# Gate rows and expert biases as full bf16 products with stacked terms, graph weights in two blocks, fewer dummy products, last unit in two banks

## The edit

The gate's rows and the biases become full 128-line bf16 operands in both expert layers. Six terms of eight lines are stacked (TERMS names the part of the row and the part of the bias of each); the second layer's rows are split into three bf16 parts by ScalarE and VectorE, and lines without a term are zero. The biases of both layers are split together. The graph network's second weights get a transfer of their own ahead of the other small inputs. Ten of the 34 dummy products go, all tables of places are new (their beginnings are shown), the last unit's second half is written to another bank and signalled by itself, and the last store is issued by ScalarE.

```diff
-ROWS = 32
 LAG = 2
 WARM = 20
 PARTS = 3
-IDLE = (8, 8, 6, 4, 4, 4)
+CONSTS = 3
+TERMS = ((0, 0), (0, 1), (0, 2), (1, 0), (1, 1), (2, 0))
+IDLE = (8, 8, 4, 4)
 BIAS_AT = (4, 6)
 UNITS = E + 1
 PHASES = 2 * GROUPS
 for p in range(PHASES):
     at = BIAS_AT[p // GROUPS]
     UNIT_LIST += [(p, e) for e in range(at)] + [(p, None)] + [(p, e) for e in range(at, E)]
+LAST_UNIT = len(UNIT_LIST) - 1
...
-SMALL = {"g0_w2": (2, P), "g0_b2": (P,), "gate_w": (2, E), "gate_b": (E,), "rank": (E,), "e0_b1": (C0,)}
-MIDDLE = {"e_b2": (2, P), "part_rows": (PARTS,), "hi_rows": (1,), "fuse_w": (5,), "slot_group": (5,), "slot_token": (2, P)}
+MIDDLE = {"e_b2": (2, P), "part_rows": (PARTS,), "fuse_w": (5,), "slot_group": (5,), "slot_token": (2, P)}
...
-    ("x1b", 0, -1), ("x1", 0, -1), ("agg0", 2, -1), ("agg0", 3, -1), ("idle", 3, -1), ("idle", 4, -1),
-    ("hid0", 1, -1), ("xt", 0, -1), ("idle", 5, -1), ("x1", 1, -1), ("score", 0, -1), ("hid0", 2, 2), ("x1", 2, 8),
-    ("xt", 1, 14), ("hid0", 3, 14), ("rows", 0, 16), ("score", 1, 22), ("xt", 2, 23), ("x1", 3, 32), ("score", 2, 43),
-    ("rows", 1, 46), ("block_turn", 0, 63), ("xt", 3, 66), ("block_tok", 0, 67), ("score", 3, 74), ("agg1", 0, 79),
-    ("rows", 2, 79), ("rows", 3, 83), ("xt", 4, 86), ("hid1a", 0, 87), ("hid1b", 0, 88), ("score", 4, 91),
-    ("supp_t", 0, 98), ("supp", 0, 100), ("conv", 0, 103), ("fuse", 0, 108), ("xt", 5, 120), ("score", 5, 124),
-    ("xt", 6, 124), ("score", 6, 135), ("xt", 7, 142), ("rows", 4, 142), ("rows", 5, 152), ("score", 7, 160),
-    ("rows", 6, 169), ("rows", 7, 188),
+    ("x1", 0, -1), ("x1b", 0, -1), ("agg0", 2, -1), ("agg0", 3, -1), ("idle", 3, -1), ("hid0", 1, -1), ("xt", 0, -1),
+    ("x1", 1, -1), ("score", 0, 0), ("hid0", 2, 4), ("x1", 2, 7), ("hid0", 3, 11), ("xt", 1, 14), ("score", 1, 19),
+    ("rows", 0, 19), ("x1", 3, 26), ("xt", 2, 27), ("rows", 1, 36), ("score", 2, 50), ("block_turn", 0, 56),
+    ("xt", 3, 56), ("block_tok", 0, 59), ("score", 3, 64), ("rows", 2, 72), ("agg1", 0, 79), ("rows", 3, 84),
...
-    ("gate_w", 0, -1), ("agg0", 0, -1), ("hid0", 0, -1), ("split", 0, -1), ("agg0", 1, -1), ("split", 1, -1),
-    ("identb", 0, -1), ("agg0", 2, -1), ("agg0", 3, -1), ("hid0", 1, -1), ("xt", 0, -1), ("split", 2, -1),
-    ("hid0", 2, 1), ("split", 3, 4), ("hid0", 3, 7), ("rows", 0, 8), ("xt", 1, 8), ("split", 4, 13), ("xt", 2, 14),
-    ("rows", 1, 23), ("split", 5, 29), ("xt", 3, 32), ("block_tok", 0, 35), ("rows", 2, 39), ("rows", 3, 41),
-    ("agg1", 0, 41), ("hid1", 0, 44), ("xt", 4, 44), ("hid1", 1, 46), ("supp_t", 0, 49), ("supp", 0, 50),
-    ("b2_hi", 0, 50), ("conv", 0, 52), ("xt", 5, 60), ("xt", 6, 62), ("parts_hi", 0, 64), ("rows", 4, 71),
-    ("xt", 7, 71), ("parts_hi", 1, 74), ("rows", 5, 78), ("parts_hi", 2, 80), ("rows", 6, 86), ("parts_hi", 3, 92),
-    ("rows", 7, 93),
+    ("agg0", 0, -1), ("hid0", 0, -1), ("gate_w", 0, -1), ("agg0", 1, -1), ("split", 0, -1), ("agg0", 2, -1),
+    ("agg0", 3, -1), ("hid0", 1, -1), ("xt", 0, -1), ("split", 1, 1), ("hid0", 2, 1), ("split", 2, 1), ("hid0", 3, 5),
+    ("identb", 0, 6), ("xt", 1, 6), ("split", 3, 9), ("rows", 0, 9), ("xt", 2, 17), ("rows", 1, 17),
+    ("block_tok", 0, 29), ("xt", 3, 29), ("split", 4, 35), ("agg1", 0, 39), ("rows", 2, 40), ("split", 5, 41),
...
-    ("stats1", 0, -1), ("gate_w", 0, -1), ("norm1", 0, -1), ("split", 0, -1), ("split", 1, -1), ("xt", 0, -1),
-    ("score_b", 0, -1), ("score", 0, -1), ("x1", 1, -1), ("sort", 0, -1), ("rank", 0, -1), ("stats1", 1, -1),
-    ("order", 0, -1), ("order_sort", 0, -1), ("norm1", 1, -1), ("rows", 0, -1), ("x1", 2, 0), ("stats1", 2, 0),
-    ("split", 2, 1), ("b2", 0, 1), ("xt", 1, 1), ("norm1", 2, 2), ("split", 3, 2), ("score_b", 1, 3), ("score", 1, 3),
...
+    ("stats1", 0, -1), ("split", 0, -1), ("gate_w", 0, -1), ("norm1", 0, -1), ("xt", 0, -1), ("x1", 1, -1),
+    ("score_b", 0, -1), ("score", 0, -1), ("stats1", 1, -1), ("sort", 0, -1), ("fuse_w", 0, -1), ("rank", 0, -1),
+    ("order", 0, -1), ("split", 1, -1), ("split", 2, -1), ("order_sort", 0, -1), ("norm1", 1, -1), ("rows", 0, -1),
+    ("x1", 2, -1), ("b2", 0, 0), ("xt", 1, 1), ("stats1", 2, 1), ("score_b", 1, 2), ("split", 3, 2), ("score", 1, 2),
...
-    ("consts", 0, 0), ("rstd0", 0, 0), ("rstd0", 1, 0), ("x_b2", 0, 0), ("rstd0", 2, 0), ("rstd0", 3, 0),
-    ("rstd1", 0, 0), ("x_b2", 1, 0), ("rstd1", 1, 0), ("x_b2", 2, 0), ("rstd1", 2, 0), ("x_b2", 3, 0),
+    ("consts", 0, 0), ("rstd0", 0, 0), ("rstd0", 1, 0), ("rstd0", 2, 0), ("rstd0", 3, 0), ("x_b2", 0, 0),
+    ("rstd1", 0, 0), ("x_b2", 1, 0), ("zeros", 0, 0), ("rstd1", 1, 0), ("x_b2", 2, 0), ("x_b2", 3, 0),
...
-        rows0 = sb("rows0", [P, B, ROWS], BF16)
+        rows0 = sb("rows0", [P, B, P], BF16)
         rows1 = sb("rows1", [P, B, E])
-        parts1 = sb("parts1", [P, B, 4, E], F32R)
-        rows_t0 = sb("rows_t0", [ROWS, B * P], BF16)
-        rows_t1 = sb("rows_t1", [ROWS, B * P], F32R)
+        parts1 = sb("parts1", [P, B, P], BF16)
+        rows1_rest = sb("rows1_rest", [P, B, E])
+        rows_t0 = sb("rows_t0", [P, B * P], BF16)
+        rows_t1 = sb("rows_t1", [P, B * P], BF16)
...
             for m in range(GROUPS):
                 sp.wait_ge(s["weighed0"], UNITS * (GROUPS + m + 1))
                 sp.dma_start(out[:, 2 * m, :], x_out[:, 2 * m, :]).then_inc(stored, 16)
-                sp.wait_ge(s["weighed1"], UNITS * (GROUPS + m + 1))
-                sp.dma_start(out[:, 2 * m + 1, :], x_out[:, 2 * m + 1, :]).then_inc(stored, 16)
+                if m < GROUPS - 1:
+                    sp.wait_ge(s["weighed1"], UNITS * (GROUPS + m + 1))
+                    sp.dma_start(out[:, 2 * m + 1, :], x_out[:, 2 * m + 1, :]).then_inc(stored, 16)
             sp.wait_ge(stored, 16 * B)
...
             def rows_copy(i):
                 act.wait_ge(s["pa_ready"], PA_USE["rows", i] + 1)
-                if i < GROUPS:
-                    copy(rows_t0[:, i * W:(i + 1) * W], pa[0:ROWS, 0:P].bitcast(BF16)).then_inc(s["pa_read"], 1)
-                else:
-                    m = i - GROUPS
-                    copy(rows_t1[:, m * W:(m + 1) * W], pa[0:ROWS, 0:W]).then_inc(s["pa_read"], 1)
+                rows_t, m = (rows_t0, i) if i < GROUPS else (rows_t1, i - GROUPS)
+                copy(rows_t[:, m * W:(m + 1) * W], pa[:, 0:P].bitcast(BF16)).then_inc(s["pa_read"], 1)
...
+            def parts_at(m, first, count):
+                at = parts1[:, gs(m), first * E:(first + count) * E]
+                return at.rearrange("p b (k e) -> p b k e", k=count)
+
             def parts_hi(m):
                 act.wait_ge(s["rows_done"], GROUPS + m + 1)
-                copy(parts1[:, gs(m), :, :], wide(rows1[:, gs(m), :], 2, 4)).then_inc(s["parts_hi"], 1)
-
-            def b2_hi_copy(_):
-                act.wait_ge(s["middle_loaded"], 16)
-                copy(b2_hi[:, :], e_b2[:, 1, :]).then_inc(s["b2_hi_done"], 1)
+                act.wait_ge(s["consts_set"], CONSTS)
+                copy(parts_at(m, 0, 3), wide(rows1[:, gs(m), :], 2, 3)).then_inc(s["parts_hi"], 1)
+
+            def parts_mid(m):
+                act.wait_ge(s["parts_rest"], m + 1)
+                copy(parts_at(m, 3, 2), wide(rows1_rest[:, gs(m), :], 2, 2)).then_inc(s["parts_mid"], 1)
...
             act.dma_start(first_w[:, :], a["first_w"]).then_inc(s["first_w_loaded"], 16)
+            act.dma_start(second_w[:, :], a["second_w"]).then_inc(s["second_w_loaded"], 16)
             act.dma_start(small[:, :], a["small"]).then_inc(s["small_loaded"], 16)
...
+            act.wait_ge(s["weighed1"], UNITS * PHASES)
+            act.dma_start(out[:, B - 1, :], x_out[:, B - 1, :]).then_inc(stored, 16)
...
+            def zeros(_):
                 nc.gpsimd.memset(rows0[:, :, :], 0.0).then_inc(s["consts_set"], 1)
+                nc.gpsimd.memset(parts1[:, :, :], 0.0).then_inc(s["consts_set"], 1)
                 nc.gpsimd.memset(supp_t[:, :, :], 0.0).then_inc(s["consts_set"], 1)
...
-                        return V.scalar_tensor_tensor(out=dst, in0=yp[at, b, :], scalar=rows[at, g, e:e + 1],
+                        y = pa[at, 0:P] if b and u == LAST_UNIT else yp[at, b, :]
+                        return V.scalar_tensor_tensor(out=dst, in0=y, scalar=rows[at, g, e:e + 1],
                                                       in1=base[at, b, :], op0=ALU.mult, op1=ALU.add)
 
                     if not new:
                         dve.wait_ge(weighed, u)
-                    if b == 0:
-                        dve.wait_ge(s["y_done"], UNIT_DONE[u])
+                    if b == 0 or u == LAST_UNIT:
+                        dve.wait_ge(s["y_done"], UNIT_DONE[u] + b)
...
+            def parts_rest(m):
+                dve.wait_ge(s["parts_hi"], m + 1)
+                V.tensor_tensor(rows1_rest[:, gs(m), :], rows1[:, gs(m), :], parts1[:, gs(m), 0:E], ALU.subtract)\
+                    .then_inc(s["parts_rest"], 1)
+
             def parts_lo(m):
-                to = gs(m)
-                dve.wait_ge(s["parts_hi"], m + 1)
```

(133 more changed lines are left out.)

17 lines of the change are left out of this document (9 added, 8 removed), and 3 rows, old and new, of the table POOL_PLACES.

## The computation

```python
def _L0_gnn_ref(x, adj, eps, W1, b1, W2, b2):
    h = (1.0 + eps) * x + jnp.einsum('bnm,bmd->bnd', adj, x)
    return jax.nn.relu(h @ W1 + b1) @ W2 + b2
...
def _L0_ffn_ref(x, Wg, bg, W1, b1, W2, b2):
    gate_scores = x @ Wg + bg
    _, idx = jax.lax.top_k(gate_scores, K)
    mask = jax.nn.one_hot(idx, E, dtype=x.dtype).sum(axis=-2)
    ...
    h = jax.nn.gelu(jnp.einsum('td,edh->teh', xf, W1) + b1[None], approximate=False)
    y = jnp.einsum('teh,ehd->ted', h, W2) + b2[None]
    out = jnp.einsum('ted,te->td', y, mf)
...
def _moe(tokens, router_w, w1, b1, w2, b2):
    ...
    out = tokens
    for e in range(E):
        h = jax.nn.gelu(tokens @ w1[e] + b1[e], approximate=False)
        y = h @ w2[e] + b2[e]
        out = out + combine[:, e:e + 1] * y
    return out
...
x = x + _L0_gnn_ref(_layernorm(x), adj, ...)
x = x + _L0_ffn_ref(_layernorm(x), ...)
x = x + _L1_gnn_ref(_layernorm(x), adj, ...)
x = x + _L1_ffn_ref(_layernorm(x), ...)
```

## The kernel as it stood

| what | value |
| --- | --- |
| time, median of 3 runs | 124.55 us (124.52 to 124.72) |
| the profiled execution | 124.52 us |
| its span, slowest core (all cores) | 122.8 us (121.7 to 122.8) |
| TensorE products (PE) busy | 118.4 us, 96% |
| VectorE (DVE) busy | 93.9 us, 76% |
| ScalarE (ACT) busy | 61.0 us, 50% |
| GpSimd (POOL) busy | 21.2 us, 17% |
| share of TensorE in the chain that ended last | 84% |
| share of DMA in that chain | 7% |

### One profiled run, no edit

One profiled execution on the slowest core, in us unless ns is written; L12 is line 12 of the kernel. 1 busy time (PEld: TensorE's weight loads), 2 busy tenths in 40 slices (PEclk: granted clock), 3 DMA queues, 4 the chain that ended last, 5 costly groups with the idle time before them and its releaser, 6 DMA issues.

```text
span 122.8 us, 2891 instructions; the slowest of 8 cores (121.7 to 122.8 us)
## 1 busy us (share of the span) xinstructions
PE 118.4 (96%) x958; PEld 111.9 (91%) x958; DVE 93.9 (76%) x412; ACT 61.0 (50%) x150; POOL 21.2 (17%) x36
## 2 busy tenths in 40 slices
PE   5999999999999999999999999999999999999990
PEld 4689889989999999999799999999999999999990
DVE  0497678899999859698645607899799989789882
ACT  2115557566454455554345535545564656464630
POOL 4253311250000050008000000049022040020000
PEclk9999999999999999999999999999999999999999
DMA  3889999830000000000000000000000000010101
GB/s 85 213 268 277 268 370 356 278 147 0 8 0 0 0 5 0 3 0 0 5 0 0 0 5 0 0 0 0 8 0 3 0 21 27 3 42 0 43 5 43
DMA packets 5198, 7.63 MB, mean 62 GB/s; under 512 B 576, under 2 KB 3264, under 8 KB 5056
## 3 DMA queue, kind: packets, MB, share of 16 engines
q1 hardware_dynamic: 4752, 6.96, 18.4%
q10 hardware_dynamic: 432, 0.48, 1.5%
HBM read 6.92 MB, written 0.52 MB: 61 GB/s over the span
## 4 chain that ended last, share of the span: by engine, by line
PE 84%; DMA 7%; SPq 3%; ACT 1%; DVE 1%; issue 1%; DVEq 0%
PE y L947 36%; PE z L925 10%; PE z L927 9%; PE z L926 9%; DMA stage<-in_e_w 7%; PE pa L994 2%; PE pa L1100 2%; PE pc L1020 1%; PE pb L1033 1%; SPq L361 1%; PE pb L986 1%; SPq L367 1%; PE pa L989 1%; PE pa L1090 1%; PE pb L1090 1%; DVE x_out L598 1%
## 5 line engine op out<-in xcount | busy, mean ns | idle before, releaser
L947 PE MATMUL y<-e_w,hid 128*128 128x128 f32 x384 | 54.2, 278 | 0.0
L947 PEld LDWEIGHTS y<-e_w,hid 128*128 128x128 f32 x384 | 48.3, 191 | 1.1 <-DVE x_out L598 0.2
L423 ACT ACTIVATE hid<-z,small 128x256 f32<-128x256 f32 x64 | 28.0, 470 | 29.0 <-PE z L927 29.0
L925 PE MATMUL z<-xt_hi,w_hi 128*128 128x256 f32 x96 | 33.2, 345 | 0.0
L927 PE MATMUL z<-xt_hi,w_lo 128*128 128x256 f32 x96 | 27.2, 283 | 0.0
L926 PE MATMUL z<-xt_lo,w_hi 128*128 128x256 f32 x96 | 27.0, 281 | 0.0
L423 ACT ACTIVATE hid<-z,late_in 128x256 f32<-128x256 f32 x32 | 15.1, 473 | 12.5 <-PE z L927 12.2
L540 POOL TENSOR_TENSOR rstd<-var_eps,pow_half 128x2 f32<-128x2 f32 x13 | 9.2, 709 | 69.4 <-DVE var_eps L643 69.4
L925 PEld LDWEIGHTS z<-xt_hi,w_hi 128*128 128x128 f32 x96 | 18.3, 191 | 0.4
L926 PEld LDWEIGHTS z<-xt_lo,w_hi 128*128 128x128 f32 x96 | 18.3, 191 | 0.1
L927 PEld LDWEIGHTS z<-xt_hi,w_lo 128*128 128x128 f32 x96 | 18.1, 188 | 0.0
(11 more groups left out here) (156 smaller groups left out, 167.5 us busy)
## 6 DMA issues: line engine op xcount, KB each, us to landing
stage<-in_e_w SPq DMA_DIRECT2D x6, 256.0 KB, 8.2
e_w<-in_e_w SPq DMA_DIRECT2D x6, 256.0 KB, 7.9
late_in<-in_late SPq DMA_DIRECT2D x1, 1412.0 KB, 11.4
out_x<-x_out SPq DMA_DIRECT2D x8, 64.0 KB, 1.7
x_in<-in_x SPq DMA_DIRECT2D x3, 128.0 KB, 5.6
adj<-in_adj SPq DMA_DIRECT2D x3, 128.0 KB, 6.5
x_res<-in_x_res SPq DMA_DIRECT2D x3, 128.0 KB, 7.5
middle<-in_middle SPq DMA_DIRECT2D x1, 263.0 KB, 7.7
```

The costliest lines, as they stand in the source:

```text
L423: nc.scalar.activation(hid[:, c % H_RING, :], z_at(c), ACT.Gelu, bias=bias)\
L925: mm(z_at(c), w1_hi[:, at], xt_hi[:, p, :], start=True, stop=False)
L947: last = mm(y_at(u)[:, b * P:(b + 1) * P], hid[:, (c - halves + 1 + k) % H_RING, b * P:(b + 1) * P], w2[:, t * P:(t + 1) * P], start=(k == ...
```

## On the chip

The changed kernel is slower: a median of 126.20 us over 12 executions, against 124.57 us for the kernel before in the same sessions. The forecast was 121.6 us.

What follows compares the result with a forecast made beforehand. TensorE, busy 96% of the span, was taken to bound the kernel. Savings of 1.2 + 0.6 + 0.3 + 0.8 + 0.1 = 3.0 us lead from 124.55 to about 121.6 us, between 120.7 and 123.1 us.

Steps and rivals of the forecast that it cites:

- the term for the start: At the start, ScalarE's 1.64 us wait for a weight quarter and dummies of 0.60 us: 0.8 us saved for both.
- the added splitting work lies on VectorE and ScalarE, which TensorE doesn't wait for here: Splitting operands into bf16 parts adds work on VectorE and ScalarE only; no time was added for it.
- The strongest way to the other side: Reordered start leaves TensorE waiting for later weight splits or the clock, 3.3 us in all: 124.9 us; slower given 0.04.
- The bias products and the transposes: Expert layers: bias pairs save 1.2 us in the second, 0.6 us in the first; gate-row transposes 0.3 us together.
- The end: Earlier first half of VectorE's last four sums and the last store on another queue: 0.1 us saved.
- The sum as such: Whole kernel: savings of 1.2 + 0.6 + 0.3 + 0.8 + 0.1 = 3.0 us.

## Review

### Why the prediction was wrong

**The main cause.** The kernel before has two GpSimd clears at its start (0.31 and 0.53 us). The change made the first larger, added a third (now 0.95, 0.95 and 0.52 us) and moved all to the place where VectorE computes the first norm of the first expert layer, on which all later work hangs. On six of eight cores the pair of norm products then took 3.05 to 3.19 us, where 0.60 us is seen on a core whose GpSimd was idle and about 1.0 us in the kernel before. TensorE, which never waited for a norm before, waited 2.1 to 2.4 us. Behind that hole the granted clock fell from 2.4 to 1.2 GHz on four cores (on the slowest it was 0.50 from 20 to 25 us). With the clears alone put back at the start, the changed kernel took 123.03 us (ratio to the kernel before 0.984), and no clock fell to half; with the clears alone moved late in the kernel before (and two scratch clears added for their length), that one took 127.49 us against 124.81 us.

**The step that failed** was the term for the start: "Waits under them remain, so I take 0.8 us for both". It was costed by what left the start, a ScalarE wait and dummies. What the new order put there was taken at nothing, without a reason. The first expert chunk then began at 19.4 us in the median of the cores, before at 17.7 us: 1.7 us later instead of 0.8 us earlier, and four cores went on at half clock for 3 to 7 us. The step "the added splitting work lies on VectorE and ScalarE, which TensorE doesn't wait for here" held: no wait of TensorE on the slowest core is for split weights. It left out GpSimd, the third engine whose order changed. The table of GpSimd's places, with "zeros" behind the second residual addition, was in the diff, and the trace of before already showed that this addition stretches the norm pair, 0.99 us beside it against 0.59 us for a later pair with no addition beside it:

```profile
14.97 0.72 POOL L547 TENSOR_TENSOR x_b<-x_res,small 128x256 f32<-128x256 f32 x1
...
15.03 0.99 DVE L650 TENSOR_SCALAR normed<-x,mean_var,rstd 128x128 f32<-128x128 f32 x2 [0.73 <-POOL rstd L540]
...
29.82 0.59 DVE L650 TENSOR_SCALAR normed<-x,mean_var,rstd 128x128 f32<-128x128 f32 x2
```

**The strongest way to the other side** was named as TensorE waiting for later weight splits or the clock, 3.3 us, 124.9 us. The clock part happened. The wait was another: the split of weights held nobody, the clears did. That the size came out near (126.20 us with the clears late, 123.03 us with them early, 3.2 us) was luck, as the wait behind it was not the one named. Slower as a whole had been given a chance of 0.04.

**The bias products and the transposes: right, under-sized.** Second layer, forecast 0.3 us per pair, measured 0.37 us (a chunk with the pair went from 1.36 to 0.99 us), about 1.5 us for four. In the first layer the stretch from the product before the pair to the end of the y unit went from 1.39 to 1.11 us in the first of four pairs and from about 1.34 to 1.11 us in two others: 0.22 to 0.28 us per pair where 0.15 us was forecast, about 1.0 us for four. The gate-row transposes, forecast at 0.3 us together, went from 0.22 us to 0.10 us per pair in the first layer, and all eight pairs from 1.8 to 0.8 us (from the start of a pair to the start of the next product). From the first chunk to the end the kernel became 2.0 us shorter (104.3 to 102.3 us) with 0.45 us of gate product moved into that stretch, so about 2.4 us, against 2.1 us forecast for products and transposes. The parts add up to about 3.4 us, more than the stretch gained; where the other 1 us went was not traced.

**The start without the clears: too high.** With the clears early, the first chunk starts at 16.95 us in the median of the cores, before at 17.7 us. Of these 0.75 us, 0.45 us is the gate product that now comes later; 0.3 us is won, not 0.8 us.

**The end, forecast at 0.1 us: right.** VectorE's last four sums took 1.11 us after and 1.13 us before; they ran back to back already, so the second bank brought nothing. The last store followed its sum after 0.03 us instead of 0.14 us, which is the 0.1 us.

**The sum as such held in the spans.** With the clears early the median span of the cores is 119.3 us, before 122.1 us: 2.8 us against the forecast 3.0 us. That is partly luck, as the start gave 0.5 us less than its term and the products and transposes 0.3 us more. The slowest core's time gained less, 1.6% or about 2.0 us. In four of five executions a pair of cores was at a mean clock near 0.976; what made it fall is not settled.

**Two losses, not one.** The stall costs 2.6 us in the median span (121.9 us with dummies run through the wait, 119.3 us without the stall). The clock is the second: from the first chunk to the end the four cores that kept it took 102.2 to 102.7 us, the four that lost it 103.0, 103.3, 103.6 and 105.2 us. With 22 dummies in the hole and the stall left as it was, no core fell to half clock and the kernel took 123.90 us (ratio 0.9928), faster than the kernel before and about 2.0 us faster than with the hole (ratio 1.0086). In the time of the slowest core the stall is smaller than in the spans: 123.90 us is 0.9 us above the 123.03 us of the kernel with early clears, whose slowest cores had the lower clock just named.

The Trainium skill, page "SBUF — State Buffer", section "Who interferes with whom", says that VectorE and GpSimd share one pair of ports, that a tensor_scalar can enter the mode that uses both, and that whichever issues first holds the pair for its whole instruction while the other blocks. The trace agrees in kind: the norms are tensor_scalar instructions, and they took 3.05 us where GpSimd started 0.05 us earlier and 0.60 us where it started 0.38 us later. Whether the norms ran in that mode, no row shows. The trace shows a longer hold than one instruction: VectorE got through only after all four GpSimd instructions in a row, 2.96 us; on one core it got through sooner, with the pair ended just behind the first clear (1.84 us). The order of the recorded starts does not settle it: on another core VectorE's first product started 0.08 us ahead of GpSimd's addition and still took 3.12 us, the pair 3.19 us. What gives VectorE the turn is not shown.

The Trainium skill, page "TensorE: Matmul & The Clock Gate", section "What's actually happening", says that the slow clock is the default state and activity releases it. This agrees with the half clock behind the hole on four cores and with its absence when dummies ran through it; two other cores had a hole of 2.3 us and kept 2.4 GHz.
